# Feed-forward gates behind the output product, normed inputs later in ScalarE's turn, the mean's sign changed by VectorE, the gates' table loaded ahead

## Chip, cores and metric

One core of one Trainium2 chip runs the whole program. The metric is the device time of the kernel in microseconds. A profiled execution gives, beside its own time, what each engine did and when: PE is TensorE (PEld its weight loads), DVE is VectorE, ACT is ScalarE, POOL is GpSimd, SP is SyncE.

## Reference

The input x is 4 sequences of 512 tokens with 128 features, float32. A dense attention block comes first, and then six local layers, each an attention over windows of 32 keys and their predecessors, and a feed-forward block with a gate:

```python
for i in range(DEPTH):          # DEPTH = 6
    x = attn_layer(shift_tokens(x), Wqkv[i], q_scale[i], k_scale[i], Wo[i]) + x
    x = ffn_layer(shift_tokens(x), ln_g[i], ln_b[i], W1[i], b1[i], W2[i], b2[i]) + x

def ffn_layer(x, g, bln, W1, b1, W2, b2):
    mu = x.mean(-1, keepdims=True)
    var = ((x - mu) ** 2).mean(-1, keepdims=True)
    xn = (x - mu) / jnp.sqrt(var + 1e-05) * g + bln
    hg = xn @ W1 + b1                      # 128 -> 2 x 341
    a, gate = jnp.split(hg, 2, -1)
    return a * jax.nn.gelu(gate, approximate=False) @ W2 + b2
```

Both the dense block and the local layers end in a layer normalisation. The local attention has 16 heads of 64 features, normed and rotated queries and keys, and a softmax over 64 keys.

## The kernel before

The dense attention takes the first 345 us or so. What the change touches is the local part. It is cut into 24 iterations (6 layers x 4 sequences) of 4 tiles of 128 tokens, 96 tiles in all. Every engine runs the same list of *slots* T = 0, 1, 2, ..., and its order in a slot is written out by hand in its own `slot(T)`; engines meet only through semaphores. In slot T the queries and keys of tile T + 4 are projected (`project_qk`, four banks j = 0 to 3), those of tile T + 1 are transposed (`transpose_qk`), the scores of tile T go through VectorE's maximum and subtraction (`maxima`, lines 1431 and 1435), ScalarE's exponential (`exps`) and VectorE's sums, and the inputs of tile T - 1 are weighed with the attention (`weigh_inputs`, "z"). The norms of the rotated tile T + 3 go VectorE (`norms`), GpSimd (`guard_norms`, line 990, tile `sm`), ScalarE (`first_guess`, lines 1296 and 1300), GpSimd (`inverse_norms`, lines 994 to 1002).

The feed-forward of iteration `it` is spread over four slots: "ln" in slot 4 it + 7 (VectorE's statistics, GpSimd's `rstd_of`), "gate" in slot 4 it + 8, "value" in slot 4 it + 9 and "out" in slot 4 it + 10; for the last iteration each is one slot earlier. I call a slot by that name below. `rstd_of` makes 1/sigma by a power (line 1012), mean times that (line 1014) and its negative `nmr` (line 1016). `norm` (line 1343) applies both on ScalarE, `ffn_norm` transposes on TensorE, `take_xnT` (line 1349) takes the result, `ffn_gate` (line 1184) makes the three gate products and `gate` (line 1353) takes them through Gelu. Gelu needs another function table of ScalarE than exponential and logarithm, so a gate slot has two table loads: one ahead of the first Gelu and `preload_act_table_set(LN_EXP)` behind the last (line 1381).

TensorE's projections, transposes, gate products, x and z go through four PSUM banks `ps_g`, used in turn. The order of uses is written down once more in `bank_uses()`, and a use waits until the fourth use before it was taken out:

```python
def bank_g(*name):
    n = gi[name]
    if n >= NG:
        pe.wait_ge(g_free, n - NG + 1)
```

`weigh_inputs` asks for all four of its banks before its first matmul (`ps = [bank_g("z", T, w) for w in range(4)]`), and the scores of the next slot stand behind it in TensorE's queue. The semaphore `g_free` counts what ScalarE has taken, in ScalarE's order.

Of the kernel before, what the change touches and what calls it, by code (L numbers as in the profile page):

```python
# [9 lines left out]
ALU = mybir.AluOpType  # L10
# [701 lines left out]
def ffn_at(op, T):  # L712

    for it in range(max(0, T // NT - 3), min(NIT, T // NT + 1)):
        if NT * it + FFN_SLOT[op] - (it == NIT - 1) == T:
            return it
# [17 lines left out]
def bank_uses():  # L734

    g, o, f = {}, {}, {}

    def use(table, *name):
        table[name] = len(table)

    for T in SLOTS:
        if ffn_at("ln", T) not in (None, NIT - 1):
            use(f, "ln", ffn_at("ln", T))
        if ffn_at("out", T) is not None:
            use(f, "out", ffn_at("out", T))
        if ffn_at("value", T) is not None:
            for k in range(3):
                use(f, "hidden", ffn_at("value", T), k)
        if T == NTILE:
            for w in range(4):  # L750
                use(g, "z", T - 1, w)
        for j in range(4):
            if 0 <= T + AHEAD < NTILE:
                use(g, "qk", T + AHEAD, j)
            if 0 <= T + 1 < NTILE:
                use(g, "qkT", T + 1, j)
            if j == 1 and ffn_at("gate", T) is not None:
                use(g, "xn", ffn_at("gate", T))
        if 0 <= T < NTILE:
            use(g, "x", T)  # L760
        if ffn_at("gate", T) is not None:
            for k in range(3):
                use(g, "gate", ffn_at("gate", T), k)
        if next_values(T):
            for e in range(2):
                use(g, "m", *next_values(T), e)
        for it, half, part in out_chunks(T):
            if part == 0:
                use(o, "attn", it, half)
        if 0 <= T - 1 < NTILE - 1:  # L770
            for w in range(4):
                use(g, "z", T - 1, w)
    return g, o, f


def local_layers(nc, a, keep, dense, always, shared, out):

    if True:
        early = Region(nc, shared.at, shared.end)

        def sem(name):
            return keep.c.enter_context(nc.semaphore(name))
# [61 lines left out]
        den_done, rden_done, norm_done, pt_done = sem("den_done"), sem("rden_done"), sem("p_normalised"), sem("pt_done")  # L844
        st_done, mv_done, var_done, rstd_done = sem("stats_done"), sem("mv_done"), sem("var_done"), sem("rstd_done")
        seeded, xw_moved = sem("scores_seeded"), [sem(f"earlier_inputs_moved{k}") for k in range(2)]
        shift_done, nmr_done, hid_done = sem("mean_scaled"), sem("nmr_done"), sem("gates_done")

        m0_taken = sem("first_values_taken")
        l_full, l_free, c_full, c_sum = sem("last_ln_full"), sem("last_ln_free"), sem("c_transposed"), sem("c_summed")  # L850
# [101 lines left out]
        def gpsimd(pool):  # L952
# [57 lines left out]
            def rstd_of(it):  # L1010
                pool.wait_ge(var_done, it + 1)
                nc.gpsimd.tensor_tensor(rstd[:], mv[:, :, 1], keep.half[:, 0:NT], ALU.pow).then_inc(rstd_done, 1)  # L1012
                pool.wait_ge(rstd_done, it + 1)
                nc.gpsimd.tensor_tensor(nmr[:], mv[:, :, 0], rstd[:], ALU.mult).then_inc(shift_done, 1)
                pool.wait_ge(shift_done, it + 1)
                nc.gpsimd.tensor_scalar(nmr[:], nmr[:], -1.0, None, ALU.mult).then_inc(nmr_done, 1)

            def last_rstd(b):
                tiles = slice(NT * b, NT * b + NT)
# [25 lines left out]
        def tensor(pe):  # L1045
# [133 lines left out]
            def ffn_gate(it, k):  # L1179
                if k == 0:  # L1180
                    pe.wait_ge(g_free, gi["xn", it] + 1)
                    pe.wait_ge(ld["w1"], 16 * (it // B + 1))
                m, c0 = FC[k], FI + 128 * k
                nc.tensor.matmul(bank_g("gate", it, k)[0:m, :], w1[:, c0:c0 + m], xnT[:], start=True, stop=True).then_inc(g_full, 1)  # L1184
# [21 lines left out]
            def slot(T):  # L1206
                if is_tile(T):
                    scores(T)
                if T == NTILE:
                    weigh_inputs(T - 1)  # L1210
                if T >= NTILE:
                    for chunk in out_chunks(T):
                        attention_out(*chunk)
                if T == FIN_SLOTS[1]:
                    last_transposes(1)
                values, gates = ffn_at("value", T), ffn_at("gate", T)
                if values is not None:
                    ffn_values(values, 0)
                for j in range(4):
                    if is_tile(T + AHEAD):  # L1220
                        project_qk(T + AHEAD, j)
                    if is_tile(T + 1):
                        transpose_qk(T + 1, j)
                    if j == 1 and gates is not None:
                        ffn_norm(gates)
                if is_tile(T):
                    transpose_x(T)
                if ffn_at("ln", T) is not None:
                    ffn_in(ffn_at("ln", T))
                if ffn_at("out", T) is not None:  # L1230
                    ffn_out(ffn_at("out", T))
                if gates is not None:
                    for k in range(3):
                        ffn_gate(gates, k)
                if next_values(T):
                    value_weights(*next_values(T))
                if values is not None:
                    ffn_values(values, 1)
                if T < NTILE:
                    for chunk in out_chunks(T):  # L1240
                        attention_out(*chunk)
                if values is not None:
                    ffn_values(values, 2)
                if is_tile(T - 1) and T < NTILE:
                    weigh_inputs(T - 1)
                if T in FIN_SLOTS and T != FIN_SLOTS[1]:
                    last_transposes(FIN_SLOTS.index(T))
# [9 lines left out]
        def scalar(act):  # L1257
# [89 lines left out]
            def take_xnT(it):  # L1347
                act.wait_ge(ld["cols"], 16 * (it // B + 1))
                nc.scalar.activation(xnT[:], full_g("xn", it)[:], ACT.Identity, bias=cols[:, 1:2], scale=cols[:, 0:1]).then_inc(g_free, 1)  # L1349
# [5 lines left out]
            def slot(T):  # L1355
                gates = ffn_at("gate", T)
                if T == NTILE + 2:
                    shift2(NIT - 1)
                if gates is not None:
                    norm(gates)  # L1360
                if T == NTILE:
                    for w in range(4):
                        take_z(T - 1, w)
                for j in range(4):
                    if is_tile(T + AHEAD):
                        take_qk(T + AHEAD, j)
                    if is_tile(T + 1):
                        take_qkT(T + 1, j)
                    if j == 1:
                        if is_tile(T):  # L1370
                            exps(T)
                        if gates is not None:
                            take_xnT(gates)
                if is_tile(T):
                    take_x(T)
                if is_tile(T) and is_tile(T + 1):
                    seed_scores(T + 1)
                if gates is not None:
                    for k in range(3):
                        gate(gates, k)  # L1380
                    act.preload_act_table_set(LN_EXP)
                if next_values(T):
                    take_value_weights(*next_values(T))
                if is_tile(T + 3):
                    first_guess(T + 3)
                if is_tile(T + AHEAD):
                    squares(T + AHEAD)
                if is_tile(T + AHEAD + 1):
                    shift(T + AHEAD + 1)
                if is_tile(T - 1) and T < NTILE:  # L1390
                    for w in range(4):
                        take_z(T - 1, w)
                it, t = tile_at(T)
                if t == 2 and 0 <= it - 1 < NIT - 1:
                    shift2(it - 1)
# [7 lines left out]
        def vector(dve):  # L1403
# [78 lines left out]
            def norm_stats(it):  # L1482
                if it == NIT - 1:
                    dve.wait_ge(l_full, 1)
                    ps = keep.ps_2[:, 1, :]
                else:
                    ps = full_f("ln", it)
                for t in range(NT):
                    nc.vector.bn_stats(stats[:, t, :], ps[:, 128 * t:128 * t + 128]).then_inc(st_done, 1)
                dve.wait_ge(st_done, NT * (it + 1))  # L1490
                for t in range(NT):
                    nc.vector.bn_aggr(mv[:, t, :], stats[:, t, :]).then_inc(mv_done, 1)
                dve.wait_ge(mv_done, NT * (it + 1))
                nc.vector.tensor_scalar(mv[:, :, 1], mv[:, :, 1], EPS, None, ALU.add).then_inc(var_done, 1)

            def hidden(it, k):
                m = FC[k]
# [222 lines left out]
```

## Time and profile before

| what | value |
|---|---|
| device time, median of 3 runs | 1896.44 us (1893.04 to 1897.27) |
| device time of the profiled execution | 1896.29 us |
| its span, first to last instruction | 1894.3 us |
| mean granted TensorE clock | 0.964 of full |
| busy: PE / DVE / ACT / POOL | 1747.2 / 1713.4 / 1408.2 / 1245.2 us |

A busy time is the sum of an engine's instructions; the span is shared by all engines. A time line gives an instruction's start and length in us from the span's start, and in brackets how long the engine had been idle before it and what released it. Small instructions overlap at their ends, so the distance between two starts, and not the length, is what one costs its engine.

### The profile page before, as it was taken

The numbers are of one execution on the slowest core, as the hardware profiler recorded it, in microseconds if no ns is written. First come the engines' busy times: TensorE is split into PE (matmuls) and PEld (weight loads), VectorE is DVE, ScalarE is ACT, GpSimd is POOL, SyncE is SP. The second block draws the span as 40 slices with busy tenths as digits, with TensorE's granted clock in tenths as the row PEclk, the third lists the DMA queues.
The fourth block names the chain that finished last, engine by engine and source line by source line (L and its number), as shares of the span: only waits on it lengthen the run. The fifth ranks groups of instructions, "written<-read, shape, count | busy, mean of one in ns | idle before, by whom it ended". The sixth has DMA issues, their size and how long they took to land.

```text
span 1894.3 us, 48747 instructions
## 1 busy us (share of the span) xinstructions
PE 1747.2 (92%) x19866; PEld 1002.8 (53%) x19866; DVE 1713.4 (90%) x1751; ACT 1408.2 (74%) x2603; POOL 1245.2 (66%) x916
## 2 busy tenths in 40 slices
PE   7999997688999999999999999999999999999886
PEld 2233322355656566556555655565556555655553
DVE  6787976899999999999999999999999999999954
ACT  0465665588888788878887888788878887888742
POOL 3011114799787778887778777778777788777731
PEclk8699998799999999999999999999999999999999
DMA  5111110000100000100001000010000010000000
GB/s 162 59 52 53 58 41 19 4 7 6 34 12 31 6 18 8 37 31 6 14 9 37 22 18 6 18 33 11 31 6 18 8 37 6 6 15 9 6 6 23
DMA packets 42501, 46.53 MB, mean 25 GB/s; under 512 B 7552, under 2 KB 34432, under 8 KB 42288
## 3 DMA queue, kind: packets, MB, share of 16 engines
q1 hardware_dynamic: 42288, 43.50, 7.7%
q8 instruction: 156, 2.56, 0.6%
q14 instruction: 57, 0.47, 0.1%
HBM read 32.80 MB, written 4.39 MB: 20 GB/s over the span
## 4 chain that ended last, share of the span: by engine, by line
PE 42%; DVE 33%; POOL 10%; issue 7%; ACT 7%; DMA 1%; SPq 0%; DVEq 0%; POOLq 0%; ACTq 0%
DVE rot L1475 6%; PE ps_g L1098 6%; DVE ss L1453 5%; PE ps_g L1142 5%; PE ps_o L1154 5%; PE ps_g L1184 4%; DVE rcos L1461 4%; PE ps_s L1129 4%; POOL rstd L1012 3%; PE ps_f L1194 3%; PE ps_s L364 3%; DVE PT L1447 3%; PE ps_o L381 3%; DVE ss_max L1431 3%; PE ps_g L359 3%
## 5 line engine op out<-in xcount | busy, mean ns | idle before, releaser
L983 POOL TENSOR_TENSOR rsin<-qk,scaled_tab 128x1024 f32<-128x1024 f32 x192 | 456.3, 2400 | 25.9 <-issue 25.9
L1098 PE MATMUL ps_g<-wqk,xs 128*128 128x512 f32 x768 | 415.5, 624 | 31.5 <-ACT qk L1291 11.2
L1154 PE MATMUL ps_o<-zT,M 128*128 128x256 f32 x1536 | 348.2, 380 | 0.0
L1154 PEld LDWEIGHTS ps_o<-zT,M 128*128 128x128 f32 x1536 | 289.4, 190 | 70.4 <-issue 29.0
L1336 ACT COPY zT<-ps_g 128x512 f32<-128x512 f32 x384 | 197.2, 600 | 166.5 <-PE ps_g L1142 165.9
L1107 PEld LDWEIGHTS ps_g<-ident,rot 128*128 128x128 f32 x1536 | 195.7, 144 | 212.2 <-issue 159.1
L1007 POOL TENSOR_TENSOR Pl<-Pl,rden_l 128x1024 f32<-128x1024 f32 x96 | 184.6, 1923 | 114.7 <-DVE rcos L1468 102.0
L1291 ACT COPY qk<-ps_g 128x512 f32<-128x512 f32 x376 | 223.9, 596 | 44.4 <-PE ps_g L1098 37.0
L1107 PE MATMUL ps_g<-ident,rot 128*128 128x128 f32 x1536 | 235.6, 278 | 2.8 <-ACT xnT L1349 2.3
L1461 DVE TENSOR_TENSOR rcos<-qk,scaled_tab 128x2048 f32<-128x2048 f32 x96 | 225.8, 2352 | 9.9
L1475 DVE TENSOR_TENSOR rot<-rcos,rn 128x2048 f32<-128x2048 f32 x96 | 234.2, 2440 | 0.4 <-issue 0.3
L1468 DVE TENSOR_TENSOR rcos<-rcos,rsin 128x2048 f32<-128x2048 f32 x96 | 221.8, 2310 | 9.9
L1453 DVE TENSOR_REDUCE ss<-sq 128x32 f32<-128x2048 f32 x96 | 218.5, 2276 | 0.0
L516 ACT ACTIVATE P<-ps_s 128x512 f32<-128x512 f32 x256 | 141.3, 595 | 101.8 <-PE ps_s L364 101.6
L1142 PE MATMUL ps_g<-PT,xw 32*128 32x512 f32 x1536 | 193.5, 618 | 6.0 <-DVE PT L1447 3.5
L595 DVE TENSOR_REDUCE negmax<-ps_g 128x1 f32<-128x512 f32 x256 | 160.5, 680 | 25.7 <-PE ps_g L359 24.8
L1306 ACT ACTIVATE sq<-qk 128x2048 f32<-128x2048 f32 x96 | 181.9, 1895 | 1.2 <-DVE qk L1418 1.0
L1129 PEld LDWEIGHTS ps_s<-kT,qT 64*32 64x32 f32 x12288 | 128.7, 106 | 82.3 <-issue 82.3
L994 POOL TENSOR_TENSOR step<-guess 128x32 f32<-128x32 f32 x96 | 77.1, 804 | 128.0 <-ACT guess L1300 127.4
L1129 PE MATMUL ps_s<-kT,qT 64*32 64x64 f32 x12288 | 145.9, 227 | 8.4 <-issue 6.1
L1098 PEld LDWEIGHTS ps_g<-wqk,xs 128*128 128x128 f32 x768 | 121.1, 195 | 59.3 <-ACT xs L1274 21.3
L1431 DVE TENSOR_REDUCE ss_max<-ps_s 128x16 f32<-128x1024 f32 x96 | 116.8, 1217 | 31.7 <-PE ps_s L1129 31.7
(145 smaller groups left out, 2863.9 us busy)
## 6 DMA issues: line engine op xcount, KB each, us to landing
wqk<-in_wqk SPq DMA_DIRECT2D x24, 256.0 KB, 3.0
Q<-q_parts SPq DMA_DIRECT2D x48, 96.0 KB
K<-k_parts SPq DMA_DIRECT2D x48, 96.0 KB
xw<-xw SPq DMA_DIRECT2D x96, 48.0 KB, 1.8
wvT<-in_wvT SPq DMA_DIRECT2D x6, 512.0 KB, 4.3
wo<-in_wo SPq DMA_DIRECT2D x6, 512.0 KB, 4.9
scaled_tab<-in_tab SPq DMA_DIRECT2D x24, 128.0 KB, 2.1
w<-in_w SPq DMA_DIRECT2D x6, 341.0 KB, 3.2
```

Source lines behind the costliest of these rows:

```text
L983: nc.gpsimd.tensor_tensor(r4[:, :, :, e, :], n4[:, :, :, 1 - e, :], sin[:, :, :, e, :].broadcast_to([128, 2, H, DH // 2]), ALU.mult).then_ ...
L1098: nc.tensor.matmul(bank_g("qk", T, j)[:], xs[:, it % 2, W + 128 * t:W + 128 * t + 128], wqk[:, S * j:S * j + S], start=True, stop=True).th ...
L1107: last = nc.tensor.transpose(ps[:, 128 * i:128 * i + 128], flat[:, S * j + 128 * i:S * j + 128 * i + 128], ident[:])
L1129: last = nc.tensor.matmul(ps_s[W * w:W * w + W, e, j, :], qT[rows, j, T % 2, W * w:W * w + W], kT[rows, j, k0:k0 + 2 * W], start=False, st ...
L1142: last = nc.tensor.matmul(ps[w][:], xw[rows, T % 2, half, :], PT[rows, :, half, :], start=half == 0, stop=half == 1, tile_position=(W * w, 0))
L1154: last = nc.tensor.matmul(ps_o[:, 0:256], M[(it // B) % 2][:, h, :], zT[:, h, 256 * half:256 * half + 256], start=h == 0, stop=h == H - 1)
L1291: nc.scalar.copy(qk[:, T % 2, 8 * j:8 * j + 8, :], full_g("qk", T, j)[:].rearrange("p (h d) -> p h d", d=DH)).then_inc(g_free, 1)
L1336: nc.scalar.copy(zT[:, :, q0:q0 + W], full_g("z", T, w)[:].rearrange("p (h q) -> p h q", h=H)).then_inc(g_free, 1)
L1453: nc.vector.tensor_reduce(ss[:], sq[:], AX.X, ALU.add).then_inc(ss_done, 1)
L1461: nc.vector.tensor_tensor(rcos[:].rearrange("p (k h) d -> p k h d", k=2), qk[:, T % 2].rearrange("p (k h) d -> p k h d", k=2), st[:, t, 0: ...
L1468: nc.vector.tensor_tensor(rcos[:], rcos[:], rsin[:], ALU.add).then_inc(sum_done, 1)
L1475: nc.vector.tensor_tensor(rot[:, T % 2], rcos[:], each(rn[:, T % 2]).broadcast_to([128, 2 * H, DH]), ALU.mult).then_inc(rot_done, 1)
```

## The change

In a gate slot TensorE transposes the normed inputs behind the fourth pair of banks and no longer behind the second, and makes the three gate products behind the slot's half of the attention's output product. `bank_uses()` follows. ScalarE takes `norm` out of the head of the slot and puts it behind the exponential; `take_xnT` goes behind the last key copy; and the three Gelus, with the table load of Gelu now written ahead of their waits, and the load of the other table behind them go past `first_guess`, `squares` and `shift`, to just ahead of the four copies of z. The negative of the mean is made by one VectorE instruction behind the variance; GpSimd's third instruction, line 1016, is gone.

```diff
--- before.py
+++ after.py
@@ -754,19 +754,19 @@
                 use(g, "qk", T + AHEAD, j)
             if 0 <= T + 1 < NTILE:
                 use(g, "qkT", T + 1, j)
-            if j == 1 and ffn_at("gate", T) is not None:
+            if j == 3 and ffn_at("gate", T) is not None:
                 use(g, "xn", ffn_at("gate", T))
         if 0 <= T < NTILE:
             use(g, "x", T)
-        if ffn_at("gate", T) is not None:
-            for k in range(3):
-                use(g, "gate", ffn_at("gate", T), k)
         if next_values(T):
             for e in range(2):
                 use(g, "m", *next_values(T), e)
         for it, half, part in out_chunks(T):
             if part == 0:
                 use(o, "attn", it, half)
+        if ffn_at("gate", T) is not None:
+            for k in range(3):
+                use(g, "gate", ffn_at("gate", T), k)
         if 0 <= T - 1 < NTILE - 1:
             for w in range(4):
                 use(g, "z", T - 1, w)
@@ -844,7 +844,7 @@
         den_done, rden_done, norm_done, pt_done = sem("den_done"), sem("rden_done"), sem("p_normalised"), sem("pt_done")
         st_done, mv_done, var_done, rstd_done = sem("stats_done"), sem("mv_done"), sem("var_done"), sem("rstd_done")
         seeded, xw_moved = sem("scores_seeded"), [sem(f"earlier_inputs_moved{k}") for k in range(2)]
-        shift_done, nmr_done, hid_done = sem("mean_scaled"), sem("nmr_done"), sem("gates_done")
+        neg_done, nmr_done = sem("mean_negated"), sem("nmr_done")
 
         m0_taken = sem("first_values_taken")
         l_full, l_free, c_full, c_sum = sem("last_ln_full"), sem("last_ln_free"), sem("c_transposed"), sem("c_summed")
@@ -1011,9 +1011,8 @@
                 pool.wait_ge(var_done, it + 1)
                 nc.gpsimd.tensor_tensor(rstd[:], mv[:, :, 1], keep.half[:, 0:NT], ALU.pow).then_inc(rstd_done, 1)
                 pool.wait_ge(rstd_done, it + 1)
-                nc.gpsimd.tensor_tensor(nmr[:], mv[:, :, 0], rstd[:], ALU.mult).then_inc(shift_done, 1)
-                pool.wait_ge(shift_done, it + 1)
-                nc.gpsimd.tensor_scalar(nmr[:], nmr[:], -1.0, None, ALU.mult).then_inc(nmr_done, 1)
+                pool.wait_ge(neg_done, it + 1)
+                nc.gpsimd.tensor_tensor(nmr[:], mv[:, :, 0], rstd[:], ALU.mult).then_inc(nmr_done, 1)
 
             def last_rstd(b):
                 tiles = slice(NT * b, NT * b + NT)
@@ -1221,7 +1220,7 @@
                         project_qk(T + AHEAD, j)
                     if is_tile(T + 1):
                         transpose_qk(T + 1, j)
-                    if j == 1 and gates is not None:
+                    if j == 3 and gates is not None:
                         ffn_norm(gates)
                 if is_tile(T):
                     transpose_x(T)
@@ -1229,9 +1228,6 @@
                     ffn_in(ffn_at("ln", T))
                 if ffn_at("out", T) is not None:
                     ffn_out(ffn_at("out", T))
-                if gates is not None:
-                    for k in range(3):
-                        ffn_gate(gates, k)
                 if next_values(T):
                     value_weights(*next_values(T))
                 if values is not None:
@@ -1239,6 +1235,9 @@
                 if T < NTILE:
                     for chunk in out_chunks(T):
                         attention_out(*chunk)
+                if gates is not None:
+                    for k in range(3):
+                        ffn_gate(gates, k)
                 if values is not None:
                     ffn_values(values, 2)
                 if is_tile(T - 1) and T < NTILE:
@@ -1356,8 +1355,6 @@
                 gates = ffn_at("gate", T)
                 if T == NTILE + 2:
                     shift2(NIT - 1)
-                if gates is not None:
-                    norm(gates)
                 if T == NTILE:
                     for w in range(4):
                         take_z(T - 1, w)
@@ -1370,15 +1367,13 @@
                         if is_tile(T):
                             exps(T)
                         if gates is not None:
-                            take_xnT(gates)
+                            norm(gates)
+                    if j == 3 and gates is not None:
+                        take_xnT(gates)
                 if is_tile(T):
                     take_x(T)
                 if is_tile(T) and is_tile(T + 1):
                     seed_scores(T + 1)
-                if gates is not None:
-                    for k in range(3):
-                        gate(gates, k)
-                    act.preload_act_table_set(LN_EXP)
                 if next_values(T):
                     take_value_weights(*next_values(T))
                 if is_tile(T + 3):
@@ -1387,6 +1382,11 @@
                     squares(T + AHEAD)
                 if is_tile(T + AHEAD + 1):
                     shift(T + AHEAD + 1)
+                if gates is not None:
+                    act.preload_act_table(ACT.Gelu)
+                    for k in range(3):
+                        gate(gates, k)
+                    act.preload_act_table_set(LN_EXP)
                 if is_tile(T - 1) and T < NTILE:
                     for w in range(4):
                         take_z(T - 1, w)
@@ -1492,6 +1492,7 @@
                     nc.vector.bn_aggr(mv[:, t, :], stats[:, t, :]).then_inc(mv_done, 1)
                 dve.wait_ge(mv_done, NT * (it + 1))
                 nc.vector.tensor_scalar(mv[:, :, 1], mv[:, :, 1], EPS, None, ALU.add).then_inc(var_done, 1)
+                nc.vector.tensor_scalar(mv[:, :, 0], mv[:, :, 0], -1.0, None, ALU.mult).then_inc(neg_done, 1)
 
             def hidden(it, k):
                 m = FC[k]
```

## Rows read from the trace of the kernel before

Times are in us from the span's start.

**Rows 1.** Two lines of the kernel: count, shortest/median/longest in ns, first and last start.

```profile
L990 POOL TENSOR_SCALAR sm<-ss x96: 319/320/2450, 310.1 to 1797.0; 128x32 f32<-128x32 f32 x96
...
L1431 DVE TENSOR_REDUCE ss_max<-ps_s x96: 1208/1217/1225, 347.9 to 1829.5; 128x16 f32<-128x1024 f32 x96
```

**Rows 2.** Stretch of slots: PE, PEld, DVE, ACT, POOL busy (count), clock, DMA.

```profile
430.00:1730.00 1300.00, 1236.98 (x15889) 772.71 (x15878) 1251.73 (x1054) 1075.59 (x2002) 1026.92 (x745) 0.99 0.06 18
```

**Rows 3.** The chain that ended last, one piece: start, length, what.

```profile
1091.15 2.35 POOL nmr L1016
```

**Rows 4.** Time line of VectorE, slot 48 (a gate slot) and around.

```profile
1086.17 0.17 DVE L1494 TENSOR_SCALAR mv<-mv 128x4 f32<-128x4 f32 x1
1086.28 2.29 DVE L1475 TENSOR_TENSOR rot<-rcos,rn 128x2048 f32<-128x2048 f32 x1
...
1093.31 1.22 DVE L1431 TENSOR_REDUCE ss_max<-ps_s 128x16 f32<-128x1024 f32 x1
1094.57 1.23 DVE L1435 TENSOR_TENSOR Pl<-ps_s,ss_max 128x1024 f32<-128x1024 f32 x1
...
1100.44 2.89 DVE L1475 TENSOR_TENSOR rot<-rcos,rn 128x2048 f32<-128x2048 f32 x1
...
1109.35 1.23 DVE L1431 TENSOR_REDUCE ss_max<-ps_s 128x16 f32<-128x1024 f32 x1 [0.87 <-PE ps_s L1129]
```

**Rows 5.** Time line of ScalarE, slot 48.

```profile
1093.53 1.51 ACT L1343 ACTIVATE xn<-ps_f,nmr,rstd 128x128 f32<-128x128 f32 x4 [0.81 <-POOL nmr L1016]
1094.92 0.59 ACT L1291 COPY qk<-ps_g 128x512 f32<-128x512 f32 x1
...
1096.81 1.12 ACT L1331 ACTIVATE Pl<-Pl 128x1024 f32<-128x1024 f32 x1
1097.77 0.83 ACT L1349 ACTIVATE xnT<-ps_g,cols 128x512 f32<-128x512 f32 x1
1098.44 0.64 ACT L1291 COPY qk<-ps_g 128x512 f32<-128x512 f32 x1
...
1101.73 1.28 ACT L1353 ACT_TABLE_LOAD   x1
1103.03 1.83 ACT L1353 ACTIVATE hid<-ps_g,cols 128x512 f32<-128x512 f32 x3
...
1106.17 0.23 ACT L1296 ACTIVATE ln_ss<-sm 128x32 f32<-128x32 f32 x1
...
1109.00 2.05 ACT L1336 COPY zT<-ps_g 128x512 f32<-128x512 f32 x4
```

**Rows 6.** Time line of GpSimd, slot 48.

```profile
1101.26 2.26 POOL L990 TENSOR_SCALAR sm<-ss 128x32 f32<-128x32 f32 x1
```

**Rows 7.** Time line of TensorE, slot 48.

```profile
1095.56 0.66 PE L1176 MATMUL ps_g<-ident,xn 128*128 128x128 f32 x4 [0.71 <-ACT qk L1291]
...
1099.71 2.81 PE L1184 MATMUL ps_g<-xnT,w 128*128 128x512 f32 x6 [0.25 <-ACT kT L1315]
1102.36 3.62 PE L1154 MATMUL ps_o<-zT,M 128*128 128x256 f32 x16
1105.90 2.00 PE L1142 MATMUL ps_g<-PT,xw 32*128 32x512 f32 x16
1107.83 1.48 PE L1129 MATMUL ps_s<-kT,qT 64*32 64x64 f32 x128
```

**Rows 8.** Time lines of TensorE: slot 0, slot 44, and slot 96 near the end.

```profile
356.36 2.04 PE L1129 MATMUL ps_s<-kT,qT 64*32 64x64 f32 x128 [2.31 <-ACT ps_s L1326]
...
1032.17 1.12 PE L1176 MATMUL ps_g<-ident,xn 128*128 128x128 f32 x4 [2.37 <-ACT qk L1291]
...
1840.90 3.66 PE L1142 MATMUL ps_g<-PT,xw 32*128 32x512 f32 x16 [3.49 <-DVE PT L1447]
```

**Rows 9.** Time lines of GpSimd and VectorE, "ln" slot 23.

```profile
708.45 1.04 POOL L1012 TENSOR_TENSOR rstd<-mv,minus_half 128x4 f32<-128x4 f32 x1 [1.81 <-DVE mv L1494]
...
708.66 2.29 DVE L1475 TENSOR_TENSOR rot<-rcos,rn 128x2048 f32<-128x2048 f32 x1 [0.29 <-issue]
```

## The prediction

> **What bounds the kernel now.** I read the page first, then the table by stage, the chain that ended last, and the time lines of the four engines over one gate slot. The local part is 96 slots; one maximum of the scores per slot marks their starts, 347.9 to 1829.5 us [rows 1], so a slot lasts 1481.6 / 95 = 15.6 us on average. In the steady stretch VectorE is busy 1251.7 of 1300 us, 96% [rows 2]: where it doesn't wait there is nothing to gain without taking work from it. So I looked for its waits. They stand where a gate slot ends: in slot 48 the next maximum waited 0.87 us for TensorE's scores [rows 4]. The chain explains it: GpSimd's negated mean is on it [rows 3], ScalarE waits for that value at the head of its slot [rows 5], and its copies, the transposes, the gate products and the scores stand behind. A second loss is the rotation's product (line 1475), 2.89 us in the gate slot and 2.29 us elsewhere [rows 4]: 0.60 us. Slot 48 lasts 1109.35 - 1093.31 = 16.04 us [rows 4]; of the 22 gate slots from 8 to 92, twelve last 16.04 or 16.05, and by the starts of the 96 instructions [rows 1] the mean is 16.19. The last of them, slot 92, has 15.64; the 21 others have 16.22.
>
> **The most that the change could give.** Without the 0.87 and the 0.60 us a gate slot falls to VectorE's own 14.57 us. I now walk the new order in slot 48, which starts at 1093.31.
>
> **ScalarE, new order.** The distances between starts [rows 5]: four `norm` instructions 1094.92 - 1093.53 = 1.39; four copies of q and k (1094.92 to 1096.81) 1.89; exponential 1097.77 - 1096.81 = 0.96; `take_xnT` 0.67; four copies, x and the two mask seeds (1098.44 to 1101.73) 3.29; table 1.30; three Gelus, the last ending 1.83 after the first begins; guess, squares and shift (1106.17 to 1109.00) 2.83.
> The first four copies now run at once, with the wait for `nmr` gone, but that wait gives nothing back: next stands the exponential, and it needs VectorE's subtraction, which ends at 1094.57 + 1.23 = 1095.80 [rows 4]. From 1095.85: exponential to 1096.81, `norm` to 1098.20, and with four copies, `take_xnT` (0.67), x and seeds to 1102.16.
> Now `first_guess` stands ahead of the Gelus, and it waits for GpSimd's `sm`. Before, that ended at 1101.26 + 2.26 = 1103.52 [rows 6], long before ScalarE asked for it at 1106.17. It takes 2.26 us and not the 0.32 us of the median [rows 1], because it starts while VectorE's rotation product runs and ends with it. Does the removed GpSimd instruction free it? Line 1016 took 2.35 us [rows 3], but by starting just behind the start of a big VectorE product; the next small one takes its place and waits out the same product. GpSimd's softmax and sine products, and `sm` behind them, come earlier only by one small instruction that nothing holds, 0.24 us. To get `sm` in ahead of the rotation at 1100.44 [rows 4], it would have to start 0.85 us earlier than at 1101.26. So I take 0.2 us: `sm` at 1103.3, and the guess at 1103.35, 1.19 us after ScalarE is ready. Bounds: no wait at all, or the old 1103.52.
> Guess, squares and shift to 1106.18, table to 1107.48, Gelus to 1109.31.
>
> **TensorE, new order.** The transposes of the normed inputs need `norm` and a bank that ScalarE takes out half a microsecond later, at about 1098.75; with x they are through at about 1099.5. The output product takes 1105.90 - 1102.36 = 3.54, the gates 1102.36 - 1099.71 = 2.65 [rows 7], so the products are ready at 1105.7. Then z asks for its four banks; the last of them holds the third gate, which ScalarE takes out at 1109.31, 3.2 us later than z began before (1105.90 [rows 7]). From z's start to the next maximum it is 1109.35 - 1105.90 = 3.45 [rows 4, 7], so that maximum comes at 1109.36 + 3.45 = 1112.8. The new slot lasts 19.5 us and VectorE idles some 5 us at its end. Against 16.22 that is +3.3 in each of 21 slots, 69. Slot 92 has no q and k copies of a new tile, no squares and no shift: I take 17.0 against 15.64, +1.3. The value, out and "ln" slots are full of VectorE's work [rows 2], so nothing is won back there.
>
> **The negation on VectorE.** One more instruction like line 1494, 0.11 us to the next start [rows 4], in 22 "ln" slots: +2.4. It lies on VectorE, ahead of the rotation.
> Here the Trainium skill has a rule (SBUF — State Buffer, Who interferes with whom): VectorE with two SBUF inputs and GpSimd reading SBUF take turns, and who starts first holds the shared port for its whole instruction. By it the power could start ahead of the delayed rotation and hold VectorE for it. In slot 23 the power did start 0.21 us ahead; it took 1.04 us, and the rotation still 2.29 us [rows 9], so the trace bears out no hold. By the rule the sum would have 22 x 0.8 = 18 more.
>
> **The table load written ahead.** Nothing: before, the load already followed the seeds without a wait [rows 5] while the gate products were running, and the number of loads stays. In the new order it begins at 1106.18, when the gate products are through (1105.7), so it waits for nothing either way. SP's copy of x hangs on x being taken by ScalarE, some 0.4 us later than before; it is wanted a slot later, so that costs nothing. In the tail the lost line 1016 saves its 0.24 us and a start; I count -0.3.
>
> **TensorE's clock.** The wait puts an idle stretch of 1105.7 to 1109.36, 3.7 us, right ahead of z. After 3.49 idle us in slot 96 z took 3.66 us, against 2.00 in slot 48 [rows 7, 8]: the lower level, 1.2 GHz. After 2.37 idle us the four transposes of slot 44 took 1.12 us, against 0.66 in slot 48 [rows 7, 8]; eleven gaps of 2.36 to 2.38 us stand in the trace before these transposes, and behind five of them they took 1.12 us. In slots like 44, TensorE also has a first gap, of some 3 us, while ScalarE is at the exponential and `norm`; a low clock behind it slows the output product and so shortens the second gap. I take 1.66 us in two thirds of 22 slots, +24. Bounds: 0, and in all of them 1.66 plus 2.04 - 1.48 = 0.56 for the scores, which took 2.04 us at the lower level in slot 0 [rows 7, 8]: 49.
>
> **Sum.** 69 + 1.3 + 2.4 - 0.3 + 24 = 96.4 on 1896.29 us for the profiled execution, which is within 0.01% of the median of the runs: 1993 us, 5% slower.
>
> **Rivals.**
> *No wait for `sm`.* If GpSimd gets in ahead of the rotation, the Gelus end at 1108.1 and a gate slot lasts 18.3 us: 21 x 2.1, less 0.5 in slot 92, and 2.4. The idle stretch shrinks to 2.4 us, so the clock mostly holds: about 1942. Against it: `sm` misses by 0.6 us. Chance 0.17.
> *Low clock in every slot, scores too:* 1896.3 + 72.4 + 49 = 2018, or over 2022 if the guess waits longer. Chance of over 2022: 0.05.
> *The port is held* as by the page's rule: 1993 + 18 = 2011; chance 0.04, inside the range.
> *Faster.* The Gelus hide behind the output product, as the order of TensorE suggests, and both VectorE losses go: 22 x 1.47 = 32 less 2.4, 1866 us. It decides at one point: the third gate must be taken by 1093.31 + 14.57 - 3.45 = 1104.4. My walk has 1109.3; guess, squares, shift and a table load (4.1 us) would all have to be out of the way. For it speaks that the old chain through GpSimd really is cut. Chance 0.06.
> *No change:* ScalarE's lead over the exponential is worth more than I see, and gain and wait cancel; 0.03.
>
> **Numbers.** The forecast holds with 0.65. From 1940 to 2022 us leaves out the two last rivals, the top and part of the first: about 2 in 10. This kernel can be told from an unchanged one by about 0.2%. Slower by more 0.91, within it 0.03, faster 0.06.
>
> **What would show each step.** Right: in gate slots ScalarE's `norm` starts after the exponential with no wait for GpSimd; the ln of the guess waits about 1 us for `sm`; z waits 3 to 4 us for line 1353; the maximum behind a gate slot waits about 5 us for the scores; the chain runs through ScalarE's Gelus; z often takes over 3 us. Wrong if the maximum waits under 1 us, if `sm` takes 0.32 us in gate slots, or if z stays at 2.0 us.

## The result and the profile after

The changed kernel takes 1983.1 us (median of 4 runs, 1981.1 to 1985.3) against 1896.1 us (4 runs): ratio 1.046, 95% interval 1.044 to 1.048. It is slower by 4.6%; 1993 was forecast. The profiled execution took 1982.9 us with a span of 1981.0 and a mean granted clock of 0.953.

The place is the one that the walk gave. By the starts of the 96 maxima, the 22 gate slots from 8 to 92 took 438.3 us together and 356.2 before: +82.1 of the 86.7 us of the span. The 63 slots between them took 4.7 us more. Here is slot 48, which starts at 1138.17, in the chain that ended last (start, length, what):

```profile
1131.25 3.08 POOL rstd L1012
...
1140.82 4.66 POOL rsin L983 x2
1145.48 0.08 issue
1145.57 2.26 POOL sm L990
...
1147.85 0.24 ACT ln_ss L1295
...
1148.25 1.89 ACT sq L1305
...
1150.67 1.28 ACT L1386
...
1151.96 1.84 ACT hid L1352 x3
...
1153.94 2.00 PE ps_g L1141 x16
1155.94 1.43 PE ps_s L1128 x91
...
1157.39 1.24 DVE ss_max L1431
```

The chain comes down GpSimd: from the power in the slot before, through the steps of the norms, the softmax product and the two sine products, to `sm`, which starts 0.28 us behind VectorE's rotation product and is over with it. From there it goes through ScalarE's guess, squares, Gelu's table and the Gelus (line 1352 was 1353) to z and the scores. Of ScalarE's time line in the same slot, these are the lines that answer to [rows 5]:

```profile
1140.68 1.06 ACT L1330 ACTIVATE Pl<-Pl 128x1024 f32<-128x1024 f32 x1 [0.33 <-DVE Pl L1435]
1141.64 1.49 ACT L1342 ACTIVATE xn<-ps_f,nmr,rstd 128x128 f32<-128x128 f32 x4
...
1147.85 0.23 ACT L1295 ACTIVATE ln_ss<-sm 128x32 f32<-128x32 f32 x1 [0.94 <-POOL sm L990]
...
1151.96 1.83 ACT L1352 ACTIVATE hid<-ps_g,cols 128x512 f32<-128x512 f32 x3
```

The norm waits for nothing, the guess 0.94 us for `sm`. VectorE's time line answers to [rows 4]:

```profile
1131.00 0.17 DVE L1494 TENSOR_SCALAR mv<-mv 128x4 f32<-128x4 f32 x1
1131.07 0.16 DVE L1495 TENSOR_SCALAR mv<-mv 128x4 f32<-128x4 f32 x1
1131.15 2.28 DVE L1475 TENSOR_TENSOR rot<-rcos,rn 128x2048 f32<-128x2048 f32 x1
...
1145.29 2.34 DVE L1475 TENSOR_TENSOR rot<-rcos,rn 128x2048 f32<-128x2048 f32 x1
...
1157.39 1.22 DVE L1431 TENSOR_REDUCE ss_max<-ps_s 128x16 f32<-128x1024 f32 x1 [4.60 <-PE ps_s L1128]
```

The rotation product is back at 2.34 us, a gain that goes into the wait behind it: 4.60 us where [rows 4] has 0.87. The negation moves the large product of its slot back by 0.04 us: from line 1494 to the product it is 0.15 us, and 0.11 in [rows 4]. TensorE, in slot 48 and then in slot 72, against [rows 7]:

```profile
1144.32 3.62 PE L1153 MATMUL ps_o<-zT,M 128*128 128x256 f32 x16
1147.77 2.74 PE L1183 MATMUL ps_g<-xnT,w 128*128 128x512 f32 x6
1153.94 2.00 PE L1141 MATMUL ps_g<-PT,xw 32*128 32x512 f32 x16 [3.43 <-ACT hid L1352]
...
1553.06 3.80 PE L1141 MATMUL ps_g<-PT,xw 32*128 32x512 f32 x16 [3.44 <-ACT hid L1352]
1556.78 1.98 PE L1128 MATMUL ps_s<-kT,qT 64*32 64x64 f32 x128
```

The same idle stretch stands ahead of both z. In slot 48 z took 2.00 us and the slot 19.22. In slot 72 z took 3.80 us and the slot 21.56: the granted clock over z was 0.50 there, which is 1.2 GHz, and 1.00 in slot 48. In 14 of the 22 slots z took 2.00 us and in 8 longer. GpSimd, against [rows 3] and [rows 6]:

```profile
1134.39 1.52 POOL L1015 TENSOR_TENSOR nmr<-mv,rstd 128x4 f32<-128x4 f32 x1
1135.87 0.23 POOL L994 TENSOR_TENSOR step<-guess 128x32 f32<-128x32 f32 x1
1136.18 2.18 POOL L996 TENSOR_TENSOR step<-step,sm 128x32 f32<-128x32 f32 x1
...
1138.96 1.90 POOL L1007 TENSOR_TENSOR Pl<-Pl,rden_l 128x1024 f32<-128x1024 f32 x1
...
1145.57 2.25 POOL L990 TENSOR_SCALAR sm<-ss 128x32 f32<-128x32 f32 x1
```

With line 1016 gone, its place behind VectorE's product was taken by the *second* small instruction, line 996; the first, line 994, slipped through the gap between two products in 0.23 us. So the softmax product starts 0.79 us into the slot and not 1.32, and `sm` 7.40 and not 7.95. Over the whole span, the waits (who for whom: total, times, longest):

```profile
DVE ss_max L1431 <- PE ps_s L1128: 125.8, 26, 6.9
...
PE ps_g L1141 <- ACT hid L1352: 57.6, 22, 3.6
...
ACT ln_ss L1295 <- POOL sm L990: 46.5, 29, 7.5
```

VectorE's wait was 31.7 us in all before.

### The profile page after: what moved, and what is told of

Its sections match the earlier page's. It is cut to its first block, busy times and chain, and to the rows that moved or that the text cites. A ratio compares the mean times of both kernels' runs of the same rounds, so it can differ in the third digit from the quotient of the medians.

```text
span 1981.0 us, 48770 instructions
## 1 busy us (share of the span) xinstructions
PE 1763.0 (89%) x19865; PEld 1016.4 (51%) x19866; DVE 1703.3 (86%) x1775; ACT 1409.1 (71%) x2603; POOL 1277.4 (64%) x892
## 4 chain that ended last, share of the span: by engine, by line
PE 34%; DVE 30%; POOL 16%; issue 9%; ACT 8%; DMA 2%; SPq 1%; DVEq 0%; POOLq 0%; ACTq 0%
DVE rot L1475 5%; POOL rsin L983 5%; PE ps_g L1141 5%; DVE ss L1453 5%; PE ps_g L1097 5%; PE ps_s L1128 4%; DVE rcos L1461 4%; PE ps_f L1193 3%; POOL rstd L1012 3%; PE ps_s L364 3%; DVE PT L1447 3%; DVE ss_max L1431 3%; POOL sm L990 3%; PE ps_g L359 3%; DVE den L1439 3%
## 5 line engine op out<-in xcount | busy, mean ns | idle before, releaser
L1097 PE MATMUL ps_g<-wqk,xs 128*128 128x512 f32 x768 | 410.3, 617 | 30.8 <-ACT qk L1290 11.5
L1153 PE MATMUL ps_o<-zT,M 128*128 128x256 f32 x1536 | 362.9, 391 | 0.0
L1153 PEld LDWEIGHTS ps_o<-zT,M 128*128 128x128 f32 x1536 | 299.5, 198 | 63.2 <-issue 22.6
L1141 PE MATMUL ps_g<-PT,xw 32*128 32x512 f32 x1536 | 204.8, 649 | 62.9 <-ACT hid L1352 57.6
L1475 DVE TENSOR_TENSOR rot<-rcos,rn 128x2048 f32<-128x2048 f32 x96 | 222.5, 2318 | 0.3 <-issue 0.2
L1141 PEld LDWEIGHTS ps_g<-PT,xw 32*128 32x128 f32 x1536 | 74.8, 193 | 161.5 <-issue 156.1
L994 POOL TENSOR_TENSOR step<-guess 128x32 f32<-128x32 f32 x96 | 89.5, 932 | 101.7 <-ACT guess L1299 101.2
```

The lines of the kernel that those rows point to most:

```text
L1097: nc.tensor.matmul(bank_g("qk", T, j)[:], xs[:, it % 2, W + 128 * t:W + 128 * t + 128], wqk[:, S * j:S * j + S], start=True, stop=True).th ...
L1141: last = nc.tensor.matmul(ps[w][:], xw[rows, T % 2, half, :], PT[rows, :, half, :], start=half == 0, stop=half == 1, tile_position=(W * w, 0))
L1153: last = nc.tensor.matmul(ps_o[:, 0:256], M[(it // B) % 2][:, h, :], zT[:, h, 256 * half:256 * half + 256], start=h == 0, stop=h == H - 1)
L1475: nc.vector.tensor_tensor(rot[:, T % 2], rcos[:], each(rn[:, T % 2]).broadcast_to([128, 2 * H, DH]), ALU.mult).then_inc(rot_done, 1)
```

## The experiments

Eight kernels. The four of each group ran on one chip, with the kernel before beside them: 1896.2 us for the first group and 1895.4 for the second.

**The negation's move alone.** To the kernel before:

```diff
-                nc.gpsimd.tensor_tensor(nmr[:], mv[:, :, 0], rstd[:], ALU.mult).then_inc(shift_done, 1)
-                pool.wait_ge(shift_done, it + 1)
-                nc.gpsimd.tensor_scalar(nmr[:], nmr[:], -1.0, None, ALU.mult).then_inc(nmr_done, 1)
+                pool.wait_ge(neg_done, it + 1)
+                nc.gpsimd.tensor_tensor(nmr[:], mv[:, :, 0], rstd[:], ALU.mult).then_inc(nmr_done, 1)
...
+                nc.vector.tensor_scalar(mv[:, :, 0], mv[:, :, 0], -1.0, None, ALU.mult).then_inc(neg_done, 1)
```

> The kernel before with one part of the change alone: the mean's sign changed by VectorE, line 1016 of GpSimd gone; all orders as before. Theory (GpSimd's chain of three small instructions is what holds a gate slot of before): the value for the norm is there 2.35 us sooner, ScalarE starts it as soon as its copies of z are through, 2.4 us sooner in half of the gate slots and 0.8 us in the others; a gate slot falls from 16.2 to between 14.6 and 15.3 us, 22 x 1.2 = 26 us less: 1870 us, between 1862 and 1880. Rival (the port rule: the power goes ahead of the delayed rotation product and holds VectorE 1 us, or the wait only changes its name): 1896 to 1915.

Measured: 1876.8 us, ratio 0.991 (0.988 to 0.993). The wait for the mean is gone: in slot 48, which starts at 1083.24, the norm follows the copies of z, and the maximum behind waits 0.58 us. ScalarE's and VectorE's time lines:

```profile
1082.62 1.51 ACT L1342 ACTIVATE xn<-ps_f,nmr,rstd 128x128 f32<-128x128 f32 x4
...
1098.45 1.23 DVE L1430 TENSOR_REDUCE ss_max<-ps_s 128x16 f32<-128x1024 f32 x1 [0.58 <-PE ps_s L1128]
```

The gate slots fell from 16.19 to 15.52 us on average, 14.7 of the 19.6 us between the two spans; 3.9 us lie ahead of the first maximum, where no edit touches anything, and 2.0 in the tail. A gate slot gains less than the 1.2 us expected, above all since five of them took 16.7 us. In slot 60 TensorE's gate products lasted 4.51 us for 2.81, at a granted clock of 0.62:

```profile
1276.64 4.51 PE L1183 MATMUL ps_g<-xnT,w 128*128 128x512 f32 x6 [0.25 <-ACT kT L1314]
```

This part of the change is a gain by itself. The rival in which the power holds VectorE did not come up: in all 22 "ln" slots the rotation product started 0.10 or 0.11 us ahead of the power.

**The Gelus back ahead of the guess.** To the changed kernel, ScalarE alone:

```diff
                 if is_tile(T) and is_tile(T + 1):
                     seed_scores(T + 1)
+                if gates is not None:
+                    act.preload_act_table(ACT.Gelu)
+                    for k in range(3):
+                        gate(gates, k)
+                    act.preload_act_table_set(LN_EXP)
...
                     shift(T + AHEAD + 1)
-                if gates is not None:
...
```

> The changed kernel with only ScalarE's Gelus and their two table loads put back right behind the mask seeds, ahead of the guess; TensorE's gate products stay behind the output product. Theory (what costs is that z's banks wait for Gelus which stand behind guess, squares and shift): ScalarE is then ahead of the gate products, which end some 12.4 us into the slot; third Gelu out at 13.1, slot 16.6 us and not 19.2, no low clock in front of z: 1983 - 21 x 2.6 - 17 = 1912 us, still some 15 above before. Rival (TensorE's new order is what costs, the Gelus' place is not): 1970 to 1983.

Measured: 1929.7 us, ratio 1.018 (1.016 to 1.021). The rival is out by 40 us, but 1912 was too good. Eight of the slots last the expected 16.65 us; ten last 18.1 to 18.8 us. TensorE's time line in one of those, slot 60:

```profile
1304.31 0.71 PE L1175 MATMUL ps_g<-ident,xn 128*128 128x128 f32 x4 [3.05 <-ACT qk L1290]
...
1305.07 5.17 PE L1153 MATMUL ps_o<-zT,M 128*128 128x256 f32 x16
1310.07 2.74 PE L1183 MATMUL ps_g<-xnT,w 128*128 128x512 f32 x6
```

The *first* idle stretch, 3.05 us while ScalarE is at the exponential and the norm, is followed by an output product of 5.17 us for 3.62, at a granted clock of 0.70. Eleven slots have such a stretch, and in ten of them the output product was slow. In the changed kernel this is hidden, since the Gelus are later still. Here the gates stand behind it and the slot pays 1.65 us. In slots such as 48 that stretch is 1.39 us, and the product took 3.62.

**The guess behind the Gelus.** To the changed kernel, `first_guess` moved in gate slots from ahead of `squares` to behind the second table load:

```diff
-                if is_tile(T + 3):
+                if is_tile(T + 3) and gates is None:
                     first_guess(T + 3)
...
                     act.preload_act_table_set(LN_EXP)
+                if is_tile(T + 3) and gates is not None:
+                    first_guess(T + 3)
```

> The changed kernel with only first_guess moved behind the Gelus in gate slots; squares and shift stay ahead of them. Theory (ScalarE loses 0.8 us to the wait for sm, on top of the guess's own 0.4 us): squares start 1.2 us sooner, the slot falls from 19.2 to 17.9 us, and the idle stretch ahead of z is shorter, so fewer low clocks: 1983 - 28 - 8 = 1947 us, 1940 to 1956. Rival (the wait for sm is not on the path, ScalarE's work alone is): only the 0.4 us, 1974 us.

Measured: 1951.0 us, ratio 1.028 (1.026 to 1.031). ScalarE's time line in slot 48, which starts at 1118.58:

```profile
1126.13 1.19 ACT L1325 CAST ps_s<-mask_bf 128x512 f32<-128x512 bf16 x2
1127.17 1.98 ACT L1305 ACTIVATE sq<-qk 128x2048 f32<-128x2048 f32 x1
...
1130.93 1.83 ACT L1352 ACTIVATE hid<-ps_g,cols 128x512 f32<-128x512 f32 x3
```

The Gelus start 12.35 us into the slot and not 13.79. The wait for `sm` was on the path, and the guess with it cost 1.4 us per slot. The time lies within the 1940 to 1956 us expected, and the rival's 1974 is out.

**The norm back at the head of the slot.** To the changed kernel:

```diff
                 gates = ffn_at("gate", T)
...
+                if gates is not None:
+                    norm(gates)
                 if T == NTILE:
...
                             exps(T)
-                        if gates is not None:
-                            norm(gates)
```

> The changed kernel with only ScalarE's norm put back at the head of the gate slot, where it fills the wait for the exponential. Theory (the guess waits for sm at 9.66 us into the slot whatever stands ahead of it): 1.39 us less work between exponential and guess only lengthens that wait, the slot stays at 19.2 us: 1983 us, within 8 us either way by the clock. Rival (the sum of ScalarE's instructions behind the exponential sets the slot): 22 x 1.39 = 31 us less, 1952.

Measured: 2001.8 us, ratio 1.056 (1.054 to 1.058), so neither number. ScalarE in slot 48, which starts at 1141.37, and TensorE:

```profile
1151.07 0.23 ACT L1295 ACTIVATE ln_ss<-sm 128x32 f32<-128x32 f32 x1 [2.12 <-POOL sm L990]
...
1155.18 1.83 ACT L1352 ACTIVATE hid<-ps_g,cols 128x512 f32<-128x512 f32 x3
```

```profile
1149.80 2.74 PE L1183 MATMUL ps_g<-xnT,w 128*128 128x512 f32 x6
1157.16 3.79 PE L1141 MATMUL ps_g<-PT,xw 32*128 32x512 f32 x16 [4.62 <-ACT hid L1352]
```

The theory's steps hold: the guess still starts 9.70 us into the slot, its wait has grown to 2.12 us, and the Gelus start at 13.81. But TensorE, done sooner, idles 4.62 us ahead of z, and now z was long in all 22 gate slots (2.59 to 3.80 us, most at 3.8). The gate slots took 27 us more than in the changed kernel and the rest of the span 8 us less. Those 27 us are TensorE's at the low clock, as the next kernel shows: 1.39 us of ScalarE's work moved out of the way made the kernel slower. With the norm at the head TensorE's first idle stretch is at most 1.42 us in the slots up to 88, and the output product took 3.62 us in every one of them.

**Work for TensorE in that idle stretch.** To the last kernel; the added products are not part of the computation and nothing reads them:

```diff
+FILL = 5
...
                         ffn_gate(gates, k)
+                if gates is not None and is_tile(T):
+                    n = gi["z", T - 1, 0]
+                    pe.wait_ge(g_free, n - NG + 1)
+                    for _ in range(FILL):
+                        nc.tensor.matmul(ps_g[n % NG][:], w1[:, 0:128], xnT[:], start=True, stop=True)
```

> The kernel with ScalarE's norm back at the head (2002 us), plus five more gate products of 128x512 on TensorE in every gate slot, behind the three real ones, into the bank that the first of z overwrites; their results are not used. They fill 4.3 of the 4.8 us in which TensorE waits for the Gelus. Theory (the 2.1 us by which its gate slots are longer than 19.2 us are z and the scores at 1.2 GHz after that idle stretch): z back to 2.0 us, slots at 19.2, 21 x 2.1 = 45 us less in spite of the added work: about 1959 us. Rival (the length of z comes from something else that the early norm brings): 2002 us or more.

Measured: 1960.2 us, ratio 1.034 (1.031 to 1.038), as expected. TensorE, slot 48, which starts at 1123.46:

```profile
1134.49 4.46 PE L1246 MATMUL ps_g<-xnT,w 128*128 128x512 f32 x10
1139.27 2.00 PE L1142 MATMUL ps_g<-PT,xw 32*128 32x512 f32 x16 [0.33 <-ACT hid L1358]
```

z starts 15.81 us into the slot, as without the filler (15.79), and takes 2.00 us. The granted clock over z is 1.00 in this slot, and 0.50 in slot 48 of the kernel without the filler. All 20 full slots up to 84 last 19.2 to 19.5 us. With TensorE kept busy, 42 us go away. The forecast's sum without its clock term, 1896.3 + 72.4 = 1969 us, is 9 us above this kernel.

**TensorE's order alone.** To the kernel before:

```diff
-                if gates is not None:
-                    for k in range(3):
-                        ffn_gate(gates, k)
                 if next_values(T):
...
                         attention_out(*chunk)
+                if gates is not None:
+                    for k in range(3):
+                        ffn_gate(gates, k)
```

> The kernel before with only TensorE's three gate products moved behind the output product; ScalarE's order, the norm and GpSimd's three instructions as before. Theory (the products' place costs by itself, since the last Gelu can no longer hide behind the output product): third Gelu ends 0.7 us behind the last product, z starts 0.75 us later than before: 22 x 0.75 = 16 us more, 1912 us. Rival (the order of TensorE is free): 1896 us.

Measured: 1912.7 us, ratio 1.008 (1.005 to 1.011). ScalarE in slot 48, which starts at 1106.50:

```profile
1114.91 1.28 ACT L1353 ACT_TABLE_LOAD   x1
1116.99 0.69 ACT L1353 ACTIVATE hid<-ps_g,cols 128x512 f32<-128x512 f32 x1 [0.80 <-PE ps_g L1184]
1117.85 0.69 ACT L1353 ACTIVATE hid<-ps_g,cols 128x512 f32<-128x512 f32 x1 [0.17 <-PE ps_g L1184]
```

Before, the 3.5 us of the output product covered the Gelus; now they wait for the products and z for them. That is the theory's mechanism, but the number is met in part by luck: z starts 13.04 us into the slot and not 12.59, so 0.45 us later and not 0.75. The gate slots took 10.6 us more. Of the 19.0 us between the two profiled spans, 5.8 lie ahead of the first maximum, where no edit touches anything, and 4.0 in the out slots. The same lines bear on the table load: here it isn't written ahead, and it runs before the wait for the product all the same. So writing it ahead has nothing to move; no run takes that line alone out of the changed kernel.

**The orders without the negation's move.** To the changed kernel, the first experiment's diff reversed.

> The changed kernel without the negation's move: GpSimd's line 1016 is back and VectorE's negation gone; all orders as in the changed kernel. Theory (the negation's move helps by GpSimd being ahead of itself: sm is written 0.5 us later without it, and the Gelus follow): guess at 10.2 us and not 9.66 into the slot, 22 x 0.5 = 11 us more: 1994 us. Rival (with the norm behind the exponential nothing waits for the mean any more, so that part is worth nothing, and VectorE is 1 us richer): 1982 us.

Measured: 2001.1 us, ratio 1.055 (1.052 to 1.057). GpSimd's `sm` and ScalarE's guess in slot 48, which starts at 1140.75:

```profile
1148.67 2.25 POOL L990 TENSOR_SCALAR sm<-ss 128x32 f32<-128x32 f32 x1
```

```profile
1150.96 0.23 ACT L1296 ACTIVATE ln_ss<-sm 128x32 f32<-128x32 f32 x1 [1.46 <-POOL sm L990]
```

Guess at 10.21 us and no longer 9.68: 0.53 us in 21 slots, 11 us. A slot with z at 2.00 us lasts 19.72. The gate slots took 25.7 us more than in the changed kernel; the other 15 us came with the low clock, as z was long in 19 slots and not in 8, and the rest of the span took 7 us less. So the negation's move is worth 18 us inside the change too, through `sm` and the clock, where nothing waits for the mean.

**The negation's move, and `take_xnT` ahead of the exponential.** To the first experiment's kernel:

```diff
                     if j == 1:
+                        if gates is not None:
+                            take_xnT(gates)
                         if is_tile(T):
                             exps(T)
-                        if gates is not None:
-                            take_xnT(gates)
```

> The kernel with the negation's move alone (1877 us), and take_xnT ahead of the exponential in ScalarE's gate slot. Theory (in half of its gate slots TensorE still waits 1.56 us for the bank of take_xnT, which stands behind an exponential that waits for VectorE; after that wait the output product sometimes falls to 1.2 GHz): slots of 14.98 us go to VectorE's 14.6, and the five of 16.7 us to the same: 22 x 0.3 + 8 = 15 us less, 1862 us. Rival (VectorE's own work is the floor already, or the later exponential holds VectorE's sums): 1877 us or more.

Measured: 1866.0 us (median of 5 runs), ratio 0.984 (0.982 to 0.986); it beats both kernels. ScalarE and VectorE in slot 60, which starts at 1266.07:

```profile
1267.12 0.84 ACT L1348 ACTIVATE xnT<-ps_g,cols 128x512 f32<-128x512 f32 x1
1268.58 1.06 ACT L1330 ACTIVATE Pl<-Pl 128x1024 f32<-128x1024 f32 x1 [0.60 <-DVE Pl L1434]
```

```profile
1280.96 1.21 DVE L1430 TENSOR_REDUCE ss_max<-ps_s 128x16 f32<-128x1024 f32 x1
```

The copy of the normed inputs fits into ScalarE's wait for the subtraction, the exponential is not late, and the next maximum waits for nothing. The slots of 16.7 us are gone, and the mean gate slot is 14.97 us. The 1862 us expected were not quite reached: eight slots, 48 among them, last 15.21 us as in the first experiment, and there the next maximum still waits 0.6 us for the scores. No run looked at why.

## Why the prediction was right, and where its terms were off

| term | forecast | measured in the traces |
|---|---|---|
| 21 gate slots at full clock | 19.5 us for 16.22, +69 | 19.2 us, +63 |
| slot 92 | 17.0 us, +1.3 | 18.35 us, +2.7 |
| negation on VectorE | +2.4 | "ln" slots 15.55 to 15.57 us, +0.5 |
| low clock in gate slots | +24 | +17: 14.6 in the 8 slots with a long z, 2 in slots 52, 76 and 88 |
| value and out slots | 0 | +4 |
| start and tail | -0.3 | 0 |
| sum | +96 | +87 |

- *The norm's wait gives nothing back.* Right: ScalarE now waits 0.33 us at the exponential, and what was behind the mean is behind VectorE's subtraction.
- *z waits for the Gelus behind guess, squares and shift.* Right, and shown from three sides: with the Gelus back 53 us go, with the guess alone moved 32, and TensorE's order by itself costs 11 in the gate slots (17 in all). The working has one slip here: from z's old start to the third Gelu's end it is 1109.31 - 1105.90 = 3.4 us, and not 3.2. The sum does not use it.
- *The guess waits for `sm`.* Right, mis-sized: 0.94 us where I had 1.19. I let GpSimd gain the one instruction that nothing holds; it gained 0.53 us, since another slipped into the gap between two VectorE products. The guess came 0.36 us sooner than forecast, which is all of the 0.3 us by which a slot is shorter.
- *Slot 92.* Mis-sized: TensorE has no projections there and idles 6.15 us, the output product falls to 5.26 us, and the Gelus wait for the gate products. I had let the first idle stretch cost nothing anywhere. TensorE's time line:

```profile
1878.41 1.09 PE L1175 MATMUL ps_g<-ident,xn 128*128 128x128 f32 x4 [6.15 <-ACT xn L1342]
...
1879.51 5.26 PE L1153 MATMUL ps_o<-zT,M 128*128 128x256 f32 x16
```

- *The negation.* Mis-sized. The 0.11 us are the distance from line 1494 to a large product; two small ones follow each other in 0.07 us, and the product starts only 0.04 us later. That would be 0.9 us in 22 slots; it came to 0.5, since slot 23, which lasted 15.95 us before, lasts 15.57. In that slot the power went ahead of the rotation product, which took 2.29 us but began 0.46 us behind line 1494 and not 0.11. [Rows 9] were read for its length alone; the profile shows nothing that it waited for. In the changed kernel the case does not arise: in all 22 "ln" slots the rotation started 0.10 or 0.11 us ahead and took 2.28 or 2.29 us, and it is the power that took 3.07 us where it took 1.04 in slot 23. So the port rival was not tested there.
- *The clock.* Right in kind, 8 slots and not 15. That the slots with a slow output product have a shorter second gap and a z of 2.00 us is in the trace too, in seven slots. The filler shows the cause of the long z where it stood in every slot; the changed kernel's 14.6 us are read from its trace by the same sign. Of the rest, slots 52 and 76 hold 1.8 us, in which TensorE pauses inside the scores with no wait on record (0.54 and 0.45 us), and that is not shown to be the clock's. The two thirds of the slots were an estimate between bounds of 0 and 49 us, so it is partly luck that the sum came within 10 us.
- *The other slots.* Out slots rose from 15.49 to 15.65 us on average; six of them last about 16.05 us, against two before. Ahead of each of the six, in the value slot, TensorE pauses inside the scores for 0.42 to 0.86 us with no wait on record, and its work of the next slot starts 0.8 us into it and not 0.2. The kernel before has such a pause ahead of each of its two. Here is the one of slot 45:

```profile
1106.03 0.45 PE L1128 MATMUL ps_s<-kT,qT 64*32 64x64 f32 x29 [0.86 <-issue]
```

What the pause is, and why there are more of them with the change, stays open.

The rival in which the Gelus hide behind the output product needed the third gate 11.1 us into the slot; it came at 15.6. The change has one part that gains, and the orders around it lose five times as much.

## What to carry to other kernels

Where an engine's instructions run in a hand-written order, walk that order with the distances between starts from the trace, and at each instruction ask for what it waits in its new place: a step moved past its neighbours inherits their waits, here a value that was 2.6 us early at the old place and 0.9 us late at the new. A result that frees buffers for another engine belongs ahead of work that nobody waits for. And take the parts of a change one at a time: the cut in GpSimd's chain alone was worth 1%, and with one more copy put into a wait 1.6%.

## What the runs showed of the hardware

In the changed kernel ten gate slots have an idle stretch of TensorE of 3.41 to 3.45 us ahead of z: z was long in seven of them and took 2.00 us in three. In seven slots the stretch is 1.7 to 1.9 us, and there z was never long. In the kernel with the norm at the head it is 3.9 to 5.35 us, and z was long in all 22. The length of that stretch alone does not decide, though: slot 76 has 3.65 us and a z of 2.00, slot 16 has 2.87 us and a z of 3.66, and in the kernel with the guess behind the Gelus z was long after 2.0 us of it in 6 of 13 slots. In the kernel with the orders alone, slot 36 has a z of 2.00 us after 3.95 us:

```profile
954.66 2.00 PE L1142 MATMUL ps_g<-PT,xw 32*128 32x512 f32 x16 [3.95 <-ACT hid L1353]
```

Moving the norm to the head of ScalarE's slot let TensorE finish sooner, lengthened that stretch and cost 19 us; giving TensorE 4.46 us of useless products in it brought 42. The Trainium skill (TensorE: Matmul & The Clock Gate, HAM oscillation — how this bites in real kernels) describes the pattern, a stage that idles TensorE on each turn and so starts its next stage at the low clock each time. The kernel with the norm at the head does that in its trace, with z long in every gate slot, mostly 3.8 us instead of 2.0; the changed kernel does it in 8 slots of 22.

A small GpSimd instruction that starts just behind a large VectorE product ended with it (2.18 us for 0.25), and one that fell into the 0.1 us between two products took 0.23 us. Taking line 1016 out of the chain, which itself lasted 2.35 us, brought what stands behind it 0.53 us forward, since the next one took its place behind the product.
